# The second layer's experts form the output rows and store them in place of a merge stage

## The chip, the cores and the metric
One Trainium2 chip, one of its cores. The metric is the device time in microseconds (us) of one execution. A core has five engines with instruction streams of their own: TensorE (PE), VectorE (DVE), ScalarE (ACT), GpSimd (POOL) and SyncE (SP). Data moves between the device's memory and the on-chip buffer over 16 DMA engines that SP, ACT and POOL feed; only POOL issues indirect DMAs, whose row addresses come from a tile.

## The reference, cut to what matters
Two layers, each a graph convolution over 106,250 sorted edges followed by a mixture of experts, act on 6250 rows of 256 words. The change touches the end of the second layer's experts. `H` there is a hidden layer of 1024 words, `Wd` has one matrix for each of 8 experts, and each row takes one expert:

```python
H = gelu(xf @ W1 + b1)
probs = softmax(H @ Wg + bg)
assign = argmax(probs, axis=-1)
for e in range(8):
    y = H @ Wd[e] + bd[e]
    out = out + where((assign == e)[:, None], probs[:, e:e+1] * y, 0.0)
return x + out          # x are the rows ahead of the layer norm, xf those behind it
```

## The kernel before, in words
The rows are padded to 6272, 49 tiles of 128 (P). The program is a list of phases. Each phase is a block in which every engine has its own instruction stream, tied to the others by semaphores; at its end all engines drain and meet, its semaphores are cleared, and they meet again (`phase`, `Core.clear` at L131). So phases don't overlap, except for work that is handed into a block as `beside`.

In order: constants are loaded (`load_all`, one SP DMA each); sort keys, layer norm; the first edge stage (`aggregate_edges` with `sort`), in which ScalarE issues one load of edge attributes in each of 464 steps, and in every fourth step (`slot_after`) also one piece of sorting work (`EdgeSort.scalar_slot`, L1438 to L1440) and one DMA that fills part of the dispatched-row arrays `xs` with zeros (`zero_fill`, made in `program`): 32 DMAs of 424 KB for layer one, then 32 of 224 KB for layer two. There are 120 such slots. Then come the dense part, the first layer's experts, the second edge stage, its dense part, and the gate.

Then layer two's experts, the part that the change is about:

- `choose` (L1929) works out on VectorE for each row its probability (`prob`) and its place: a row of `xs[1]`, sorted by expert, each expert's part padded to whole chunks of 128. There are 56 chunks (`CHUNKS1`), 7168 slots for 6272 rows. Slots that no row takes stay zero from the fill.
- `dispatch` (L2039) works in 7 groups of 7 tiles with two buffers. SP loads a group's normed rows `xn3` (L2059, 896 KB), once the stores of the group before the last have landed (semaphore `gone`). POOL copies the places into a tile (L2068), waits for the load and issues 7 indirect stores (L2075), 128 rows of 1 KB each.
- `experts` (L2084) takes the chunks one by one. SP loads a chunk (L2140) as soon as TensorE has transposed the chunk before the last. TensorE transposes it (L2151), multiplies with `w1` (L2164) and then with the chunk's expert `w2` (L2174), three chunks in flight (`stages`). ScalarE applies the gelu (L2191) and issues the store of the result to `ys[1]` (L2197). VectorE copies the transposed rows out of PSUM (L2215) and adds the bias (L2222).
- `rows_pass` (L192) merges, again in 7 groups of 7 tiles: SP loads `x3` (L243), POOL gathers each row's result from `ys[1]` by its place (L252, L257), VectorE multiplies by the probability (L271) and adds `x3` (L279), ScalarE issues the store to `out` (L318).

The first layer uses the same functions with two experts a row, and its merge also prepares the second edge stage.

Of the kernel before, what the change touches and what calls it, by code (L numbers as in the profile page):

```python
# [7 lines left out]
FP32 = mybir.dt.float32  # L8
# [9 lines left out]
P = 128  # L18
D = 256
# [55 lines left out]
REC0 = 2  # L75
REC1 = 3


# [112 lines left out]
@phase  # L191
def rows_pass(c, name, x_in, ys=None, place=None, top=0, prob=None, x_out=None, norm=None, beside=None):  # L192

# [5 lines left out]
    with ExitStack() as ctx:  # L199
# [3 lines left out]
        if ys is not None:  # L203
            r = c.sb(ctx, name + "_r", [P, 2, top, GROUP, D], FP32)
            z = c.sb(ctx, name + "_z", [P, 2, GROUP, D], FP32)
            at = c.sb(ctx, name + "_at", [P, 2, GROUP, top], I32)
            got = [c.sem(f"{name}_got{u}") for u in range(2)]
            stored = [c.sem(f"{name}_stored{u}") for u in range(2)]
            staged = c.sem(name + "_staged")
            partly = c.sem(name + "_partly")  # L210
            added = c.sem(name + "_added")
            per = 16 * GROUP * top
        if norm is not None:
# [24 lines left out]
        @block.sync  # L238
        def _(sp):
            def body(g, u):  # L240
                if old(g, 2):
                    sp.wait_ge(normed if ys is None else added, g - 1)
                sp.dma_start(x[:, u], tiles_view(x_in)[bass.ds(g, 1)].rearrange("o p a d -> p (o a) d")).then_inc(loaded[u], 16)  # L243
            pairs(sp, GROUPS, body)

        if ys is not None:
            @block.gpsimd
            def _(pool):
                def body(g, u):
                    if old(g, 2):  # L250
                        pool.wait_ge(added, g - 1)
                    pool.tensor_copy(at[:, u], place[:, bass.ds(g * GROUP, GROUP)]).then_inc(staged, 1)  # L252
                    pool.wait_ge(staged, g + 1)  # L253
                    pool.sem_inc(passed, 1)  # L254
                    for t in range(GROUP):
                        for k in range(top):
                            pool.indirect_dma_start(  # L257
                                out=r[:, u, k, t], out_offset=None, in_=ys,
                                in_offset=bass.IndirectOffsetOnAxis(ap=at[:, u, t, k:k + 1], axis=0)).then_inc(got[u], 16)
                pairs(pool, GROUPS, body)  # L260
# [1777 lines left out]
@phase  # L2038
def dispatch(c, name, xn, place, top, xs, beside=None):  # L2039

    nc = c.nc
    with ExitStack() as ctx:
        x = c.sb(ctx, name + "_x", [P, 2, GROUP, D], FP32)
# [3 lines left out]
        staged = c.sem(name + "_staged")  # L2047
        passed = c.sem(name + "_passed")
        block = ctx.enter_context(nc.Block())
        if beside is not None:  # L2050
            beside(block)
        per = 16 * GROUP * top

        @block.sync
        def _(sp):
            def body(g, u):
                if not (static(g) and g < 2):
                    sp.wait_ge(gone[u], (g // 2) * per)
                sp.dma_start(x[:, u], tiles_view(xn)[bass.ds(g, 1)].rearrange("o p a d -> p (o a) d")).then_inc(loaded[u], 16)  # L2059
            pairs(sp, GROUPS, body)  # L2060

        @block.gpsimd
        def _(pool):
            def body(g, u):
                if old(g, 2):
                    pool.wait_ge(gone[u], (g // 2) * per)
                    pool.sem_inc(passed, 1)
                pool.tensor_copy(at[:, u], place[:, bass.ds(g * GROUP, GROUP)]).then_inc(staged, 1)  # L2068
                pool.wait_ge(loaded[u], (g // 2) * 16 + 16)
                pool.sem_inc(passed, 1)  # L2070
                pool.wait_ge(staged, g + 1)
                pool.sem_inc(passed, 1)
                for t in range(GROUP):
                    for k in range(top):
                        pool.indirect_dma_start(  # L2075
                            out=xs, out_offset=bass.IndirectOffsetOnAxis(ap=at[:, u, t, k:k + 1], axis=0),
                            in_=x[:, u, t], in_offset=None).then_inc(gone[u], 16)
# [6 lines left out]
def experts(c, name, xs, ys, chunks, expert, ident, hid, w1, b1, w2, b2, beside=None):  # L2084

# [10 lines left out]
    with ExitStack() as ctx:  # L2096
        x = c.sb(ctx, name + "_x", [P, 2, D], FP32)
        x_t = c.sb(ctx, name + "_xt", [P, 2, KD, P], FP32)
        h_t = c.sb(ctx, name + "_ht", [P, 2, kh, P], FP32)
        y = c.sb(ctx, name + "_y", [P, 2, D], FP32)  # L2100
        px = [c.ps(ctx, f"{name}_px{u}", [P, KD, P]) for u in range(2)]
# [79 lines left out]
        def _(act):  # L2181
            def body(s, u):
# [16 lines left out]
            for v in range(2):  # L2199
                act.wait_ge(stored[v], 16 * (chunks // 2))  # L2200

        @block.vector
        def _(dve):
            def body(s, u):
# [37 lines left out]
def const_arrays():  # L2242
# [14 lines left out]
        "node_ids": np.arange(NODES_PAD, dtype=np.int16)[None, :],  # L2257
        "iota": np.arange(UNITS * P, dtype=f)[None, :],
        "earlier": (q[:, None] < q[None, :]).astype(f),
        "ident": np.eye(P, dtype=f),  # L2260
# [17 lines left out]
def program(nc, a, out):  # L2278
    with ExitStack() as ctx:
# [26 lines left out]
        place0 = c.sb(ctx, "place0", [P, TILES, TOP0], I32)  # L2306
        consts = {"ident": ident, "ones": ones, "halves": halves, "bucket": bucket, "earlier": earlier, "node_ids": node_ids, "iota": iota}
        set_const = c.sem("set_const")
# [3 lines left out]
        with ExitStack() as ctx_g:  # L2312
# [5 lines left out]
            with ExitStack() as ctx_c:  # L2318
# [14 lines left out]

                zeros = c.sb(ctx_c, "zeros", [P, CHUNKS0 * D // 128], FP32)
                zeroed = c.sem("fill_zeroed")
                with ExitStack() as ctx_o:
# [79 lines left out]
        with ExitStack() as ctx_f:  # L2416
# [44 lines left out]
```

## Time and profile before

| | us |
|---|---|
| median of 3 runs | 4699.97 (4699.61 to 4708.43) |
| profiled execution, its own time | 4699.98 |
| its span, first to last instruction | 4698.3 |
| TensorE busy in the span | 3307.9 (70%), mean granted clock 0.819 |
| VectorE, POOL, ScalarE busy | 2316.4, 2417.2, 851.7 |

The profile is of one execution. "Busy" leaves out waits, semaphores and the issuing of DMAs by SP and ACT; an indirect DMA on POOL counts as busy while POOL prepares it. Names ending in q (SPq, POOLq) are an engine's sequencer. Starts are us from the span's start, and a group of instructions is named by line, engine, operation and tiles, out<-in. Clock is a share of TensorE's full 2.4 GHz.

### The profile page before, as it was taken

What the parts mean: (1) busy time and instruction counts of PE and PEld (TensorE: products, weight loads), DVE (VectorE), ACT (ScalarE), POOL (GpSimd) and SP (SyncE); (2) the same over time, 40 slices, a digit from 0 to 9 for tenths busy, and PEclk for the clock granted to TensorE, in tenths of its full rate; (3) what the DMA queues carried; (4) which work ended last, traced back from release to release, by engine and by line L of the source; (5) the groups of instructions that cost most, each with busy time, mean ns of one, the idle gap of its engine ahead of it and who ended that gap; (6) DMA issues with size and microseconds to landing.
All of it is one profiled execution on the core that took longest, in us unless ns stands there. A gap on an engine that the chain in (4) does not pass through costs nothing. (4 is left out here: it accounts for less than half of the span.)

```text
span 4698.3 us, 76300 instructions
## 1 busy us (share of the span) xinstructions
PE 3307.9 (70%) x18703; PEld 2533.4 (54%) x18704; DVE 2316.4 (49%) x5257; ACT 851.7 (18%) x2471; POOL 2417.2 (51%) x2251
## 2 busy tenths in 40 slices
PE   5487887878879846099940666666666899739991
PEld 4254554545545735089940344444444689729991
DVE  7677878788873778033334344444444431301112
ACT  0122332333222300023310000000000134313330
POOL 0277777777765669730035777777777200040005
PEclk9688988989999755599975777777777799869995
DMA  2766655544442740322246333333333421331115
GB/s 91 225 162 171 164 146 157 134 130 130 131 109 70 193 134 12 136 68 70 71 139 206 105 105 106 106 106 105 106 106 106 98 81 48 107 122 36 37 35 169
DMA packets 527622, 532.72 MB, mean 113 GB/s; under 512 B 205017, under 2 KB 450442, under 8 KB 526666
## 3 DMA queue, kind: packets, MB, share of 16 engines
q0 software_dynamic: 102880, 262.88, 19.6%
q1 hardware_dynamic: 253856, 138.95, 10.9%
q10 hardware_dynamic: 170698, 128.74, 8.9%
q8 instruction: 74, 1.21, 0.1%
q14 instruction: 114, 0.93, 0.1%
HBM read 406.36 MB, written 123.92 MB: 113 GB/s over the span
## 5 line engine op out<-in xcount | busy, mean ns | idle before, releaser
L1584 POOL DMA_INDIRECT e_rows<-xn,e_rec x832 | 916.8, 1102 | 439.6 <-issue 234.9
L1665 PE MATMUL e_pa<-e_rows,e_pick 128*128 x1928 | 716.5, 528 | 571.1 <-DVE e_pick L1609 552.1
L1584 POOL DMA_INDIRECT e_rows<-y,e_rec x868 | 822.1, 947 | 311.0 <-issue 228.1
L1665 PEld LDWEIGHTS e_pa<-e_rows,e_pick 128*128 128x128 f32 x1928 | 463.2, 260 | 824.1 <-issue 751.7
L1665 PE MATMUL e_pa<-e_msg,e_pick 128*128 128x256 f32 x1856 | 579.9, 439 | 210.5 <-DVE e_msg L1605 208.9
L1665 PEld LDWEIGHTS e_pa<-e_msg,e_pick 128*128 128x128 f32 x1856 | 345.0, 207 | 420.0 <-DVE e_msg L1605 251.2
L1609 DVE TENSOR_SCALAR e_pick<-node_ids,e_rec 128x128 f32 x964 | 294.7, 376 | 481.1 <-SPq L1540 242.8
L2174 PE MATMUL x_po<-w,x_ht 128*128 x1744 | 402.9, 379 | 0.0
L252 POOL COPY m_at<-place 128x14 int32 (+3 forms) x14 | 2.8, 203 | 767.8 <-POOLq L131 767.8
L1357 ACT ACTIVATE so_pick_lo<-iota,so_minus_lo 128x128 bf16<-128x128 f32 x832 | 249.8, 388 | 616.7 <-PE so_py L1372 434.1
L1654 PE MATMUL e_pe<-w_edge,e_attr 64*128 64x256 f32 x1856 | 353.9, 461 | 2.1 <-DVE so_moved L908 2.1
L2174 PEld LDWEIGHTS x_po<-w,x_ht 128*128 128x128 f32 x1744 | 319.1, 190 | 36.8
L1605 DVE TENSOR_TENSOR e_msg<-e_rows,e_pe 128x512 f32<-128x512 f32 x464 | 315.5, 680 | 21.3 <-PE e_pe L1654 20.6
L2222 DVE TENSOR_TENSOR x_y<-x_po,b 128x256 f32<-128x256 f32 x162 | 68.7, 424 | 516.8 <-PE x_po L2174 516.8
L2075 POOL DMA_INDIRECT xs<-d_x,d_at x147 | 284.6, 1936 | 67.2 <-issue 40.2
L1824 POOL DMA_INDIRECT rec<-sorted,dest x224 | 219.2, 979 | 153.9 <-POOLq L131 71.1
L1617 DVE TENSOR_TENSOR agg<-agg,e_pa 128x256 f32 x482 | 200.9, 417 | 180.8 <-PE e_pa L1665 179.3
L1617 DVE TENSOR_TENSOR agg_t<-agg_t,e_pa 128x256 f32 x464 | 194.5, 419 | 146.9 <-PE e_pa L1665 141.7
L596 ACT ACTIVATE o_h<-o_pb,o_b_both 128x128 f32<-128x128 f32 x98 | 30.6, 364 | 1208.3 <-PE o_pb L632 1208.3
L1654 PEld LDWEIGHTS e_pe<-w_edge,e_attr 64*128 64x128 f32 x1856 | 151.0, 199 | 151.9 <-issue 139.0
L1602 DVE TENSOR_TENSOR e_pick<-node_ids,e_rec 128x256 f32 x464 | 196.2, 423 | 68.4 <-issue 37.1
L2068 POOL COPY d_at<-place 128x14 int32 (+3 forms) x14 | 2.8, 203 | 439.1 <-POOLq L131 439.1
(289 smaller groups left out, 4757.3 us busy)
## 6 DMA issues: line engine op xcount, KB each, us to landing
e_attr<-in_attr_pairs ACTq DMA_DIRECT2D x464, 64.0 KB
x_x<-xs SPq DMA_DIRECT2D x162, 128.0 KB
ys<-x_y ACTq DMA_DIRECT2D x162, 128.0 KB
e_rows<-y,e_rec POOLq DMA_INDIRECT x868, 2.7
xs<-zeros ACTq DMA_DIRECT2D x32, 424.0 KB
so_ids<-ids_src ACTq DMA_DIRECT2D x64, 208.0 KB
e_rows<-xn,e_rec POOLq DMA_INDIRECT x832
g_x<-x SPq DMA_DIRECT2D x98, 128.0 KB, 2.1
```

The costliest lines, as they stand in the source:

```text
L1357: last = nc.scalar.activation(self.pick_lo[:, v, j], self.consts["iota"][:, 0:P], ACT.Abs, bias=self.minus_lo[:, h, a:a + 1])
L1584: pool.indirect_dma_start(out=rows[:, u, k], out_offset=None, in_=table, in_offset=bass.IndirectOffsetOnAxis(ap=rb[:, u, k, row_word:row_w ...
L1602: nc.vector.tensor_tensor(pick[:, u % 2], node_ids[:, bass.ds(shift, P)].unsqueeze(1).broadcast_to([P, PAIR, P]), ids[:, :, 1].bitcast(FP3 ...
L1605: nc.vector.tensor_tensor(msg[:, u % 2], rows[:, bass.ds(slot, 1)].rearrange("p o k d -> p (o k) d"), pe_edge[u % 2][:, :, 0:D], ALU.mult) ...
L1609: last = nc.vector.tensor_scalar(pick[:, u % 2, k], node_ids[:, bass.ds(shift, P)], ids[:, k, 0:1].bitcast(FP32), ids[:, k, 2:3].bitcast(F ...
L1617: nc.vector.tensor_tensor(at_tile, at_tile, pa[u % 2][:, 0:D].rearrange("p (k n) -> p k n", k=KD), ALU.add).then_inc(added, 1)
L1654: last = nc.tensor.matmul(pe_edge[u % 2][:, k, 0:D], at[q, u], w_edge[q], start=True, stop=True)
L1665: last = nc.tensor.matmul(pa[u % 2][:, 0:D], pick[:, u % 2, k], moving, start=k == 0, stop=k == PAIR - 1)
L1824: pool.indirect_dma_start(out=self.units, out_offset=bass.IndirectOffsetOnAxis(ap=self.dest[:, g // RANK_BLOCKS, g % RANK_BLOCKS, j:j + 1] ...
L2075: pool.indirect_dma_start(out=xs, out_offset=bass.IndirectOffsetOnAxis(ap=at[:, u, t, k:k + 1], axis=0), in_=x[:, u, t], in_offset=None).t ...
L2174: last = nc.tensor.matmul(po[v][:, 0:D], h_t[:, v, m], w2[:, bass.ds(e, 1), m].rearrange("p o n -> p (o n)"), start=m == 0, stop=m == kh - 1)
L2222: nc.vector.tensor_tensor(y[:, v], po[v][:, 0:D], b2[:, bass.ds(e, 1)].rearrange("p o n -> p (o n)"), ALU.add).then_inc(out_done, 1)
```

## The change
A dispatched row of the second layer becomes 516 words (`WHOLE`): 256 of the normed row, 256 of `x3`, then a row code, the probability and two spare words. `dispatch` loads both sources into one tile, VectorE writes code and probability beside them, and POOL scatters rows of 2064 bytes. The code is 7168 plus the row's number and comes from a constant that a phase of its own loads ahead of the dispatch. `experts` keeps the second half of each row (`kept`), takes as address the larger of the code and the slot's own number (so that empty slots go to the first 7168 rows of a longer output), forms probability times result plus `x3` on VectorE, and POOL stores the rows indirectly into `out`. ScalarE's stores and the last `rows_pass` go. The zero fill is cut otherwise: 53 DMAs of 256 KB and 28 of 516 KB. The first layer's rows stay 256 words wide and take the branches they took (the diff's `in_order` is used by no call).

```diff
+ADDRESSED = D + 4
+WHOLE = 2 * D + 4
...
 def dispatch(...):
+        width = xs.shape[1]
+        sources = top if rows_id is not None else 1
+        x = c.sb(ctx, name + "_x", [P, 2, sources, GROUP, width], FP32)
...
+        parts = [(xn, k, 0) for k in range(sources)] + ([(x_rows, 0, D)] if x_rows is not None else [])
...
-                sp.dma_start(x[:, u], tiles_view(xn)[bass.ds(g, 1)].rearrange("o p a d -> p (o a) d")).then_inc(loaded[u], 16)
+                for rows, k, at_word in parts:
+                    sp.dma_start(x[:, u, k, :, at_word:at_word + D],
+                                 tiles_view(rows)[bass.ds(g, 1)].rearrange("o p a d -> p (o a) d")).then_inc(loaded[u], 16)
...
+            @block.vector
+            def _(dve):
+                def body(g, u):
+                    if not (static(g) and g < 2):
+                        dve.wait_ge(gone[u], (g // 2) * per)
+                    tiles = bass.ds(g * GROUP, GROUP)
+                    word = width - 4
+                    if prob is not None:
+                        nc.vector.tensor_copy(x[:, u, 0, :, word + 1], prob[:, tiles])
+                    for k in range(sources):
+                        last = nc.vector.tensor_copy(x[:, u, k, :, word].bitcast(I32), rows_id[:, tiles, k])
+                    last.then_inc(addressed, 1)
...
 def experts(...):
+        addressed, whole = width >= ADDRESSED, width == WHOLE
+        x = c.sb(ctx, name + "_x", [P, 2, width], FP32)
...
-                    sp.wait_ge(x_turned, n - 1)
+                    sp.wait_ge(noted if addressed else x_turned, n - 1)
+                    if addressed:
+                        sp.wait_ge(x_turned, n - 1)
...
-                if runs(n):
+                if runs(n) and not addressed:
                     act.wait_ge(out_done, n + 1)
                     act.sem_inc(passed, 1)
                     act.dma_start(ys[bass.ds(n * P, P), :], y[:, v]).then_inc(stored[v], 16)
...
+            @block.gpsimd
+            def _(pool):
+                def body(n, u):
+                    pool.wait_ge(out_done, n + 1)
+                    pool.sem_inc(passed, 1)
+                    if old(n, 2):
+                        pool.wait_ge(stored[u], (n // 2) * 16)
+                        pool.sem_inc(passed, 1)
+                    pool.tensor_copy(at[:, u], rows_at[:, bass.ds(n, 1)]).then_inc(staged, 1)
+                    pool.wait_ge(staged, n + 1)
+                    pool.sem_inc(passed, 1)
+                    pool.indirect_dma_start(out=ys, out_offset=bass.IndirectOffsetOnAxis(ap=at[:, u, 0:1], axis=0),
+                                            in_=y[:, u], in_offset=None).then_inc(stored[u], 16)
...
-                    nc.vector.tensor_tensor(y[:, v], po[v][:, 0:D], b2[:, bass.ds(e, 1)].rearrange("p o n -> p (o n)"),
-                                            ALU.add).then_inc(out_done, 1)
+                    with_bias = nc.vector.tensor_tensor(y[:, v], po[v][:, 0:D], b2[:, bass.ds(e, 1)].rearrange("p o n -> p (o n)"), ALU.add)
+                    if whole:
+                        with_bias.then_inc(biased, 1)
+                        dve.wait_ge(biased, n + 1)
+                        dve.wait_ge(noted, n + 1)
+                        nc.vector.scalar_tensor_tensor(y[:, v], y[:, v], kept[:, v, D + 1:D + 2], kept[:, v, 0:D],
+                                                       ALU.mult, ALU.add).then_inc(out_done, 1)
...
+                if runs(s) and addressed:
+                    dve.wait_ge(loaded[u], (s // 2) * 16 + 16)
+                    code = x[:, u, width - 4:width - 3].bitcast(I32)
+                    if whole:
+                        if old(s, 2):
+                            dve.wait_ge(out_done, s - 1)
+                        nc.vector.tensor_copy(kept[:, u], x[:, u, D:])
+                    nc.vector.tensor_scalar(rows_at[:, bass.ds(s, 1)], code, slots[:, bass.ds(s, 1)], None, ALU.max).then_inc(noted, 1)
...
 def program(...):
-        xs = [c.dram(f"xs{i}", [n * P, D], FP32) for i, n in enumerate((CHUNKS0, CHUNKS1))]
-        ys = [c.dram(f"ys{i}", [n * P, D], FP32) for i, n in enumerate((CHUNKS0, CHUNKS1))]
+        xs = [c.dram("xs0", [CHUNKS0 * P, D], FP32), c.dram("xs1", [CHUNKS1 * P, WHOLE], FP32)]
+        ys = [c.dram("ys0", [CHUNKS0 * P, D], FP32)]
...
+        slots = c.sb(ctx, "slots", [P, CHUNKS0], FP32)
...
-                names = ("ident", "halves", "bucket", "earlier", "node_ids", "iota") + tuple(k for k, n in sizes)
+                names = ("ident", "slots", "halves", "bucket", "earlier", "node_ids", "iota") + tuple(k for k, n in sizes)
...
-                zero_fill = [(x.rearrange("(p r) d -> p (r d)", p=P)[:, j * n * D // 32:(j + 1) * n * D // 32].rearrange("p (i m) -> p i m", i=4),
-                              zeros[:, 0:n * D // 128].unsqueeze(1).broadcast_to([P, 4, n * D // 128]))
-                             for x, n in zip(xs, (CHUNKS0, CHUNKS1)) for j in range(32)]
+                zero_fill = [(x.rearrange("(p r) d -> p (r d)", p=P)[:, 2 * j * x.shape[1]:2 * (j + 1) * x.shape[1]].rearrange("p (i m) -> p i m", i=4),
+                              zeros[:, 0:x.shape[1] // 2].unsqueeze(1).broadcast_to([P, 4, x.shape[1] // 2]))
+                             for x, n in zip(xs, (CHUNKS0, CHUNKS1)) for j in range(n // 2)]
...
-            dispatch(c, "d1", rows["xn3"], place, TOP1, xs[1], beside=fetch.finish)
-            experts(c, "x1", xs[1], ys[1], CHUNKS1, expert, ident, HID1, w1, b1, w2, b2)
-            rows_pass(c, "m1", rows["x3"], ys[1], place, TOP1, prob, out)
+            rows_code = c.sb(ctx_f, "rows_code", [P, TILES, TOP1], I32)
...
+            load_all(c, "code", [(rows_code[:], a["rows_code"])])
+            dispatch(c, "d1", rows["xn3"], place, TOP1, xs[1], beside=while_dispatching, rows_id=rows_code, x_rows=rows["x3"], prob=prob)
+            experts(c, "x1", xs[1], out, CHUNKS1, expert, ident, HID1, w1, b1, w2, b2, slots=slots)
```

## Rows read from the trace of the kernel before

**Rows 1.** The page: the span, and the chain that ended last, by line.
```profile
span 4698.3 us, 76300 instructions
...
POOL m_r L257 1%; DMA m_r<-ys,m_at 0%; DVE m_r L271 0%; DVE m_z L279 0%; POOL m_at L252 0%; POOLq L199 0%; POOLq L94 0%; POOLq L253 0%; POOLq L254 0%; POOLq L131 0%
```

**Rows 2.** Windows: stretch, us; busy PE, PEld, DVE, ACT, POOL; PEclk, DMA share, GB/s.
```profile
4111.86:4190.66 78.80, 0.00 (x0) 0.00 (x0) 0.00 (x0) 0.00 (x0) 48.62 (x56) 0.50 0.48 163
4190.66:4604.40 413.74, 408.43 (x2800) 381.71 (x2800) 44.91 (x112) 128.96 (x449) 0.00 (x0) 0.99 0.11 36
4604.40:4698.30 93.90, 0.00 (x0) 0.00 (x0) 28.35 (x14) 0.00 (x0) 62.30 (x56) 0.50 0.62 205
```

**Rows 3.** Timeline, second dispatch: start, duration, engine, line, operation [idle before <- releaser].
```profile
4111.86 55.10 SPq L2059 DMA_DIRECT2D d_x<-xn  x7
...
4118.16 1.01 POOL L2075 DMA_INDIRECT xs<-d_x,d_at  x1 [6.08 <-DMA d_x<-xn]
...
4126.78 0.20 POOL L2068 COPY d_at<-place 128x7 int32<-128x7 int32 x1
...
4183.34 0.96 POOL L2075 DMA_INDIRECT xs<-d_x,d_at  x1 [0.30 <-issue]
4190.66 45.57 SPq L2140 DMA_DIRECT2D x_x<-xs  x10
...
4192.66 0.29 PEld L2151 LDWEIGHTS x_px<-ident,x_x 128*128 128x128 f32 x2 [92.24 <-DMA x_x<-xs]
```

**Rows 4.** Timeline, end of the experts and start of the merge.
```profile
4601.25 0.42 DVE L2222 TENSOR_TENSOR x_y<-x_po,b 128x256 f32<-128x256 f32 x1 [3.02 <-PE x_po L2174]
4604.45 0.19 POOL L252 COPY m_at<-place 128x7 int32<-128x7 int32 x1 [420.15 <-POOLq L131]
...
4605.63 1.00 POOL L257 DMA_INDIRECT m_r<-ys,m_at  x1 [0.99 <-POOL m_at L252]
...
4615.97 2.03 DVE L271 TENSOR_TENSOR m_r<-m_r,prob 128x1792 f32<-128x1792 f32 x1 [14.30 <-DMA m_r<-ys,m_at]
4616.43 2.39 POOL L257 DMA_INDIRECT m_r<-ys,m_at  x1 [0.30 <-issue]
```

**Rows 5.** Drains at the ends of the dispatches and of the merge: min/median/max ns, first and last start.
```profile
L2042 POOLq DRAIN  x2: 4062/6063/8064, 1994.1 to 4185.9; - x2
...
L199 ACTq DRAIN  x1: 8/8/8, 4697.5 to 4697.5; - x1
```

**Rows 6.** POOL's indirect stores: both dispatches' rows (98 and 49), then sort records.
```profile
L2075 POOL DMA_INDIRECT xs<-d_x,d_at x147: 956/960/144251, 1721.2 to 4183.3; - x147
...
L1824 POOL DMA_INDIRECT rec<-sorted,dest x42: 954/958/1409, 2003.6 to 2058.1; - x42
```

**Rows 7.** DMA, 4111 to 4190: GB/s in 40 slices, then packets, MB, share.
```profile
GB/s 2 204 373 339 77 133 66 133 66 113 372 301 77 66 132 333 331 81 52 156 389 251 131 14 212 391 182 133 26 321 376 108 98 66 129 71 133 66 0 0
...
q1 hardware_dynamic: 6384, 6.42, 26.0%
q0 software_dynamic: 2352, 6.43, 21.9%
```

**Rows 8.** SP's loads of groups 2 and 3 in the second dispatch.
```profile
L2059 SPq DMA_DIRECT2D d_x<-xn x2: 382/385/388, 4128.4 to 4138.0; - x2
```

**Rows 9.** First edge stage: the fill's issues up to three times, then the edge attributes' loads.
```profile
L1440 ACTq DMA_DIRECT2D xs<-zeros x5: 455/456/465, 186.8 to 244.9; - x5
...
L1440 ACTq DMA_DIRECT2D xs<-zeros x33: 455/456/468, 186.8 to 538.8; - x33
...
L1440 ACTq DMA_DIRECT2D xs<-zeros x61: 455/457/1479, 186.8 to 828.4; - x61
...
L1565 ACTq DMA_DIRECT2D e_attr<-in_attr_pairs x464: 334/339/1739, 184.9 to 1382.8; - x155
```

**Rows 10.** First dispatch: POOL's first store, and VectorE's costliest pass meanwhile (busy, mean | idle).
```profile
1721.21 144.25 POOL L2075 DMA_INDIRECT xs<-d_x,d_at  x1 [10.76 <-DMA d_x<-xn]
...
L1882 DVE TENSOR_TENSOR dg_weighted<-dg_tile,deg 128x2400 bf16<-128x2400 bf16 x49 | 68.5, 1398 | 0.0
```

More of the change, by code:

```diff
@@ L191, in rows_pass @@
 @phase
-def rows_pass(c, name, x_in, ys=None, place=None, top=0, prob=None, x_out=None, norm=None, beside=None):
+def rows_pass(c, name, x_in, ys=None, place=None, top=0, prob=None, x_out=None, norm=None, beside=None, in_order=False):
     nc = c.nc
@@ L211, in rows_pass @@
             added = c.sem(name + "_added")
-            per = 16 * GROUP * top
+            per = 16 * top if in_order else 16 * GROUP * top
         if norm is not None:
@@ L243, in body @@
                 sp.dma_start(x[:, u], tiles_view(x_in)[bass.ds(g, 1)].rearrange("o p a d -> p (o a) d")).then_inc(loaded[u], 16)
+                if in_order:
+                    for k in range(top):
+                        sp.dma_start(r[:, u, k], tiles_view(ys[k])[bass.ds(g, 1)].rearrange("o p a d -> p (o a) d")).then_inc(got[u], 16)
             pairs(sp, GROUPS, body)
-        if ys is not None:
+        if ys is not None and not in_order:
             @block.gpsimd
@@ L2038, in dispatch @@
 @phase
-def dispatch(c, name, xn, place, top, xs, beside=None):
+def dispatch(c, name, xn, place, top, xs, beside=None, rows_id=None, x_rows=None, prob=None):
     nc = c.nc
     with ExitStack() as ctx:
-        x = c.sb(ctx, name + "_x", [P, 2, GROUP, D], FP32)
+        width = xs.shape[1]
+        sources = top if rows_id is not None else 1
+        x = c.sb(ctx, name + "_x", [P, 2, sources, GROUP, width], FP32)
         at = c.sb(ctx, name + "_at", [P, 2, GROUP, top], I32)
@@ L2047, in dispatch @@
         staged = c.sem(name + "_staged")
+        addressed = c.sem(name + "_addressed")
         passed = c.sem(name + "_passed")
@@ L2058, in body @@
                     sp.wait_ge(gone[u], (g // 2) * per)
-                sp.dma_start(x[:, u], tiles_view(xn)[bass.ds(g, 1)].rearrange("o p a d -> p (o a) d")).then_inc(loaded[u], 16)
+                for rows, k, at_word in parts:
+                    sp.dma_start(x[:, u, k, :, at_word:at_word + D],
+                                 tiles_view(rows)[bass.ds(g, 1)].rearrange("o p a d -> p (o a) d")).then_inc(loaded[u], 16)
             pairs(sp, GROUPS, body)
+        if rows_id is not None:
+            @block.vector
[10 more added lines that the diff above has]
+                    last.then_inc(addressed, 1)
+                nc.vector.memset(x[:, :, :, :, width - 4:], 0.0).then_inc(addressed, 1)
+                dve.wait_ge(addressed, 1)
+                pairs(dve, GROUPS, body)
         @block.gpsimd
@@ L2068, in body @@
                 pool.tensor_copy(at[:, u], place[:, bass.ds(g * GROUP, GROUP)]).then_inc(staged, 1)
-                pool.wait_ge(loaded[u], (g // 2) * 16 + 16)
+                pool.wait_ge(loaded[u], ((g // 2) * 16 + 16) * len(parts))
                 pool.sem_inc(passed, 1)
+                if rows_id is not None:
+                    pool.wait_ge(addressed, g + 2)
+                    pool.sem_inc(passed, 1)
                 pool.wait_ge(staged, g + 1)
@@ L2076, in body @@
                             out=xs, out_offset=bass.IndirectOffsetOnAxis(ap=at[:, u, t, k:k + 1], axis=0),
-                            in_=x[:, u, t], in_offset=None).then_inc(gone[u], 16)
+                            in_=x[:, u, k if sources > 1 else 0, t], in_offset=None).then_inc(gone[u], 16)
             pairs(pool, GROUPS, body)
@@ L2083, in experts @@
 @phase
-def experts(c, name, xs, ys, chunks, expert, ident, hid, w1, b1, w2, b2, beside=None):
+def experts(c, name, xs, ys, chunks, expert, ident, hid, w1, b1, w2, b2, beside=None, slots=None):
     nc = c.nc
@@ L2096, in experts @@
     with ExitStack() as ctx:
-        x = c.sb(ctx, name + "_x", [P, 2, D], FP32)
+        width = xs.shape[1]
+        addressed, whole = width >= ADDRESSED, width == WHOLE
+        x = c.sb(ctx, name + "_x", [P, 2, width], FP32)
         x_t = c.sb(ctx, name + "_xt", [P, 2, KD, P], FP32)
         h_t = c.sb(ctx, name + "_ht", [P, 2, kh, P], FP32)
+        if addressed:
+            rows_at = c.sb(ctx, name + "_rows_at", [P, chunks], I32)
+            at = c.sb(ctx, name + "_at", [P, 2, 1], I32)
+            noted = c.sem(name + "_noted")
+            staged = c.sem(name + "_staged")
+        if whole:
+            kept = c.sb(ctx, name + "_kept", [P, 2, D + 4], FP32)
+            biased = c.sem(name + "_biased")
         y = c.sb(ctx, name + "_y", [P, 2, D], FP32)
@@ L2198, in _ @@
             stages(act, body)
-            for v in range(2):
-                act.wait_ge(stored[v], 16 * (chunks // 2))
+            if not addressed:
+                for v in range(2):
+                    act.wait_ge(stored[v], 16 * (chunks // 2))
+        if addressed:
+            @block.gpsimd
[8 more added lines that the diff above has]
+                    pool.wait_ge(staged, n + 1)
+                    pool.sem_inc(passed, 1)
+                    pool.indirect_dma_start(out=ys, out_offset=bass.IndirectOffsetOnAxis(ap=at[:, u, 0:1], axis=0),
+                                            in_=y[:, u], in_offset=None).then_inc(stored[u], 16)
+                pairs(pool, chunks, body)
+                for v in range(2):
+                    pool.wait_ge(stored[v], 16 * (chunks // 2))
         @block.vector
@@ L2221, in body @@
                         dve.wait_ge(stored[v], (n // 2) * 16)
-                    nc.vector.tensor_tensor(y[:, v], po[v][:, 0:D], b2[:, bass.ds(e, 1)].rearrange("p o n -> p (o n)"),
-                                            ALU.add).then_inc(out_done, 1)
+                    with_bias = nc.vector.tensor_tensor(y[:, v], po[v][:, 0:D], b2[:, bass.ds(e, 1)].rearrange("p o n -> p (o n)"), ALU.add)
[5 more added lines that the diff above has]
+                                                       ALU.mult, ALU.add).then_inc(out_done, 1)
+                    else:
+                        with_bias.then_inc(out_done, 1)
+                if runs(s) and addressed:
+                    dve.wait_ge(loaded[u], (s // 2) * 16 + 16)
+                    code = x[:, u, width - 4:width - 3].bitcast(I32)
+                    if whole:
+                        if old(s, 2):
+                            dve.wait_ge(out_done, s - 1)
+                        nc.vector.tensor_copy(kept[:, u], x[:, u, D:])
+                    nc.vector.tensor_scalar(rows_at[:, bass.ds(s, 1)], code, slots[:, bass.ds(s, 1)], None, ALU.max).then_inc(noted, 1)
             stages(dve, body)
@@ L2258, in const_arrays @@
         "iota": np.arange(UNITS * P, dtype=f)[None, :],
+        "rows_code": (CHUNKS1 * P + np.arange(TILES)[None, :, None] * P + q[:, None, None]).astype(np.int32),
+        "slots": (np.arange(CHUNKS0)[None, :] * P + q[:, None]).astype(f),
         "earlier": (q[:, None] < q[None, :]).astype(f),
@@ L2306, in program @@
         place0 = c.sb(ctx, "place0", [P, TILES, TOP0], I32)
-        consts = {"ident": ident, "ones": ones, "halves": halves, "bucket": bucket, "earlier": earlier, "node_ids": node_ids, "iota": iota}
+        consts = {"ident": ident, "ones": ones, "halves": halves, "bucket": bucket, "earlier": earlier, "slots": slots, "node_ids": node_ids, "iota": iota}
         set_const = c.sem("set_const")
@@ L2332, in _ @@
                         dve.wait_ge(set_const, 2)
-                zeros = c.sb(ctx_c, "zeros", [P, CHUNKS0 * D // 128], FP32)
+                zeros = c.sb(ctx_c, "zeros", [P, WHOLE // 2], FP32)
                 zeroed = c.sem("fill_zeroed")
@@ L2456 @@
            for k, v in arrays.items()}
-    out = nc.dram_tensor("out", (NODES_PAD, D), FP32, kind="ExternalOutput").ap()
+    out = nc.dram_tensor("out", (CHUNKS1 * P + NODES_PAD, D), FP32, kind="ExternalOutput").ap()
     program(nc, aps, out)
     result = run(nc, [{"in_" + k: v for k, v in arrays.items()}], core_ids=[0])
-    return np.asarray(result.results[0]["out"])[:NODES]
+    return np.asarray(result.results[0]["out"])[CHUNKS1 * P:CHUNKS1 * P + NODES]
```

3 lines of the change are left out of this document (added).

## The prediction

> **What bounds the kernel now.** I read the windows by stage first, then the timelines of the last three stages, then the queues and drains around them. The span is 4698.3 us [rows 1]: stages that follow one another with a barrier between, so a change is worth what the stage it touches gains or loses. The last three are the second layer's dispatch, its experts, and the merge [rows 2]. The merge takes 93.9 us, TensorE and ScalarE compute nothing in it, and the chain that ended last lies in it: POOL issuing 49 indirect gathers, one after another [rows 1, 2]. The experts stage is TensorE's: 408 of 414 us busy at a granted clock of 0.99 (2.4 GHz), 7.3 us for each of 56 chunks [rows 2]. In the dispatch POOL sets the pace: 49 indirect stores in 66.1 us, while the DMA engines are 48% busy [rows 2, 3]. A measurement of this kernel can tell about 0.2% (9 us) from no change.
>
> **What goes.** The last result of the experts is written at 4601.25 + 0.42 = 4601.67 and the span ends at 4698.3 [rows 1, 4]: 96.6 us, with 49 gathers, 7 loads of x, 7 stores and 14 VectorE passes in them. Put back at that place: one fused multiply-add on VectorE, priced as its neighbour of the same shape at 0.42, with 0.2 for two semaphores (0.6); POOL's copy of the addresses and the gap to its DMA, 4604.45 to 4605.63, 1.2; the DMA's issue, 1.0 [rows 4]; from the end of a phase's last issue (4184.30) to POOL's drain (4185.9), 1.6 [rows 3, 5]; the drain; and the way out, 0.8 (ScalarE's last drain at 4697.5 to the end) [rows 1, 5].
>
> The drain is a term that is easily missed. POOL leaves a phase through a drain that took 8.06 us after the first dispatch's 98 indirect stores and 4.06 after the second's 49 [rows 5, 6]: 82 to 83 ns for each. The merge has such a drain too, under its last VectorE passes. The experts stage will have 56 of POOL's DMAs and nothing behind them: 56 x 83 ns = 4.6 us (0 if a drain were owed only where DMAs are issued in quick succession; two rows on one line through zero speak for the count). Put back: 0.6 + 1.2 + 1.0 + 1.6 + 4.6 + 0.8 = 9.8, so **86.8 us** are gained.
>
> **The dispatch.** Each of its 7 groups now loads two sources (the normed rows and x) and scatters rows of 2064 bytes instead of 1024. POOL's price for an issue does not follow the row: stores of sort records, a few words a row, take 0.958, those of 1024 bytes 0.960 [rows 6]. A group's 7 take 8.6 (4118.16 to 4126.78), and 66.1 - 7 x 8.6 leaves 1.0 between groups: 9.6 a group [rows 3], which stays. The DMA engines do not. In a window of 79 us the loads took 26.0% and the scatter 21.9% of 16 engines [rows 7]: 20.5 us for 7 loads (2.93 each) and 17.3 for 7 groups of stores (2.47 each), 5.4 of 9.6. After: 2 x 2.93 = 5.87 and 2.47 x 2.016 = 4.98, together 10.85 a group. That is over POOL's 9.6, so the engines become the bound, and there are two buffers only. A buffer's turn is 8.6 of issuing, 1.6 until SP issues the next load (4126.78 to 4128.4), some 1.6 of latency (the experts' first load took 2.0, of which its 128 KB are 0.4 at 2.93 for 896), and the load, 5.87 alone and up to 10.85 if all stores of the other buffer share it [rows 3, 8]: 17.7 to 22.7 for two groups. I take the upper end, 11.3 a group, since the other buffer's stores run for nearly the whole load: 1.7 x 6 = 10.3. The first group's second load adds 2.9 and the last, longer store 0.4: **+13.6**. Ends: 1 (POOL keeps the pace) and 41 (rival B). VectorE's words for address and probability are few, written while a load is under way, at no cost unless POOL waits for them (then one pass, under 0.42, a group).
>
> Ahead of it stands a new phase that loads the address codes on SP: an issue of 0.4 and a landing of 2.0 at most, by the experts' first load, and a turn of phases as at the end, 0.8 [rows 3, 5, 8]: **+3.2** (2 to 4).
>
> **The experts' loop.** TensorE's work does not change. Each chunk adds to VectorE a fused pass, a copy of 260 words and a one-word maximum, each at most 0.42 by the bias pass of 256 [rows 4], to the two passes of that length it has: at most 2.1 of 7.3. SP's load of chunk n+2 now waits for the copy of chunk n, which stands on VectorE behind the bias of chunk n-2; so it is issued some 1.7 us into a chunk's turn instead of 0.4, and TensorE wants it at the next turn, 5.6 later. The first such load took 2.0 and moves twice the bytes (0.4 more): cover some 3 us, and nothing else is queued on SP. POOL needs copy, gap and issue, 2.2 of 7.3, and the store's buffer is wanted two turns later. ScalarE loses 56 store issues. So 0 in the loop, **+0.4** at its start. If the cover were short, each microsecond missing would cost 56.
>
> **The zero fill.** The second layer's slots grow from 7.34 to 14.79 MB (56 x 128 rows), 7.45 more; 64 issues become 81, beside the first edge stage. The price is read from the pace of that stage, where the fill is issued every fourth step. 28 such intervals took 293.9 us with 424 KB in each (244.9 to 538.8) and 289.6 with 224 KB (538.8 to 828.4); the 55 from there to the last step took 554.4 (828.4 to 1382.8), nearly all without a fill, 282.2 for 28 [rows 9]. So 11.7 us for 12.2 MB, 7.4 for 6.4 MB, 4.3 for the difference of 5.7: 0.75 to 1.2 us per MB. The late steps may be quicker for other reasons, so I take 0.8: **+6** (0 to 9). One more constant costs SP an issue at the start, 0.4 [rows 8]: **+0.4**.
>
> **Sum.** -86.8 + 3.2 + 13.6 + 0.4 + 6.0 + 0.4 = -63.2. The profiled execution's own time is 4699.98, 1.7 above its span and equal to the median of the runs to 0.01: 4636.8, say **4637 us**.
>
> **Rivals.**
> A. The dispatch stays POOL's. For: slices of its window reach 391 GB/s [rows 7], so the engines can do more than their mean price says, and a row twice as long may cost less than twice. Against: the two-buffer turn. Dispatch +1, fill 0: 4699.98 - 86.8 + 3.2 + 1.0 + 0.4 + 0.4 = **4618**.
>
> B. The longer rows scatter dearer. They begin on no even kilobyte, in the tile as in memory; no row shows such a store. At twice the price per byte a group's stores take 9.96, with the loads 15.8: (15.8 - 9.6) x 6 + 3.3 = 41 in place of 13.6: **4664**. In the Trainium skill, "DMA: Bandwidth & Descriptors", section "How a descriptor splits into AXI transactions", a read that does not start on a 256-byte boundary fetches from the boundary below it. By that rule alone a 2064-byte row is an estimated 6% dearer (128 unused bytes on the mean): 1 or 2 us on the sum, not 27; no run here shows it.
>
> C. The other side: VectorE starves POOL in the experts' loop. An indirect store that began at 1721.21 lasted 144.25 us while VectorE ran 49 rounds of passes with two inputs in SBUF, back to back [rows 10]. In the merge the gather of 4616.43, beside such a pass, took 2.39 instead of the 1.00 of the first [rows 4]. The change puts a pass with two SBUF inputs, and a copy, beside every POOL store. Were POOL's turn to grow from 2.2 past 7.3 us a chunk, TensorE would wait for its stores; at 7.3 + 63.2/56 = 8.4 the gain is gone, and at 9.0 the time is 4637 + 1.7 x 56 = **4732**. Against: VectorE is busy 45 of 414 us there [rows 2], some 115 at most after, so a pause comes in every chunk. In the Trainium skill, "SBUF — State Buffer", section "Who interferes with whom", a two-port copy holds the ports that POOL writes descriptors through, while a tensor-tensor pass was not seen to stall such a DMA. The rows differ: tensor-tensor passes held both of these. By the page the copy alone would hold POOL, by the rows the fused pass too; both are under 1 us a chunk.
>
> **Numbers.** My sum 0.57 (its own range 4626 to 4648), A 0.18, B 0.20, C 0.05, of which 0.03 is slower by over 0.2% and 0.02 within. The range runs from A's time to most of B's: 4619 to 4659. Faster 0.95, same 0.02, slower 0.03.
>
> **What would show it.** No stage after the experts, which end in POOL's drain of some 4.6 us; loads of the dispatch spaced 11 us instead of 9.6, a first wait of 9 instead of 6.1, a DMA share near 0.9; a chunk still every 7.3 us with TensorE waiting for no load; the first edge stage some 6 us longer. I am wrong if the dispatch stays at 79 us (A) or takes 115 and more (B), if TensorE in the experts waits for x or POOL's stores take microseconds (C), or if the first edge stage moves by 15 us.

## The result, and the profile after

The changed kernel takes 4651.1 us (median of 3 runs, 4644.52 to 4655.0) against 4699.97: a ratio of 0.989 (95%: 0.986 to 0.991), faster by 49 us. The forecast was 4637 in a range of 4619 to 4659, so direction and range held, and 14 us of the expected 63 did not come. The narrower range that the prediction gave its own sum, 4626 to 4648, was missed by 3 us.

The span of the profiled execution is 49.1 shorter, and it splits by stage. The first row ends where `choose` ends (4110.96 before, 4121.65 after), the last begins where the last bias pass ends.

| stage | before, us | after, us | difference | forecast |
|---|---|---|---|---|
| all ahead of the dispatch | 4110.96 | 4121.65 | +10.7 | +6.4 |
| loading the codes | 0.90 | 3.44 | +2.5 | +3.2 |
| dispatch, first load to the experts' first load | 78.8 | 101.4 | +22.6 | +13.6 |
| experts, to the end of the last bias pass | 411.0 | 412.7 | +1.7 | +0.4 |
| what follows | 96.6 | 10.0 | -86.6 | -86.8 |

The page of the changed kernel, its span and the chain that ended last by line:

```profile
span 4649.2 us, 76917 instructions
...
PE x_ph L2207 4%; PE x_po L2217 4%; PE x_px L2194 0%; DMA x_x<-xs 0%; POOL out L2258 0%; DVE x_y L2289 0%; DVE x_y L2284 0%; SPq L2183 0%; POOL x_at L2255 0%; POOLq L96 0%; POOLq L2253 0%; DVEq L2284 0%; POOLq L2255 0%; POOLq L2257 0%; POOLq L2254 0%
```

POOL's gathers, which ended the chain in [rows 1], are gone; the chain now runs through TensorE in the experts, with POOL's last store at its end.

Windows of the changed kernel, dispatch and experts (columns as in [rows 2]):

```profile
4125.09:4226.49 101.40, 0.00 (x0) 0.00 (x0) 2.00 (x15) 0.00 (x0) 48.60 (x56) 0.50 0.76 254
4226.49:4639.19 412.70, 409.27 (x2800) 382.72 (x2800) 95.48 (x279) 128.98 (x449) 64.21 (x110) 0.99 0.17 53
```

POOL is busy 48.6 us in the dispatch, as in [rows 2], though the stage is 22.6 longer: it waits. The DMA engines are busier (0.76 against 0.48), yet not full. The experts are still TensorE's; the 64 us of POOL and the 51 more of VectorE lie beside it.

Timeline of the changed kernel's dispatch (columns as in [rows 3]):

```profile
4122.54 0.33 SPq L2315 DMA_DIRECT2D rows_code<-in_rows_code  x1
...
4125.09 0.38 SPq L2069 DMA_DIRECT2D d_x<-xn  x1
...
4133.68 1.01 POOL L2106 DMA_INDIRECT xs<-d_x,d_at  x1 [8.37 <-issue]
...
4142.29 0.20 POOL L2096 COPY d_at<-place 128x7 int32<-128x7 int32 x1
...
4144.83 0.38 SPq L2069 DMA_DIRECT2D d_x<-xn  x1
4144.91 0.17 DVE L2084 COPY d_x<-rows_code 128x7 int32 x1
...
4151.87 0.20 POOL L2096 COPY d_at<-place 128x7 int32 x1
4157.11 0.17 DVE L2082 COPY d_x<-prob 128x7 f32 x1 [12.02 <-DMA xs<-d_x,d_at]
4157.14 0.37 SPq L2069 DMA_DIRECT2D d_x<-xn  x1
...
4157.78 0.98 POOL L2106 DMA_INDIRECT xs<-d_x,d_at  x1 [5.71 <-DVE d_x L2084]
...
4166.35 0.20 POOL L2096 COPY d_at<-place 128x7 int32 x1
...
4170.58 0.38 SPq L2069 DMA_DIRECT2D d_x<-xn  x1
...
4178.44 0.20 POOL L2096 COPY d_at<-place 128x7 int32 x1
...
4184.09 0.37 SPq L2069 DMA_DIRECT2D d_x<-xn  x1
...
4185.35 0.98 POOL L2106 DMA_INDIRECT xs<-d_x,d_at  x1 [6.71 <-issue]
...
4193.93 0.20 POOL L2096 COPY d_at<-place 128x7 int32 x1
4195.62 0.98 POOL L2106 DMA_INDIRECT xs<-d_x,d_at  x1 [1.50 <-issue]
...
4197.46 0.38 SPq L2069 DMA_DIRECT2D d_x<-xn  x1
...
4218.30 0.96 POOL L2106 DMA_INDIRECT xs<-d_x,d_at  x1 [0.30 <-issue]
...
4226.49 5.55 SPq L2183 DMA_DIRECT2D x_x<-xs  x4
...
4229.23 1.50 PE L2194 MATMUL x_px<-ident,x_x 128*128 128x128 f32 x4 [116.93 <-DMA x_x<-xs]
```

One turn can be followed here. POOL has issued the second group's stores at 4151.87; they land at 4157.11, 5.2 us later (VectorE's write into the buffer had waited for them), and only then is the buffer loaded anew (4157.14). The load of the other buffer, issued at 4144.83, is there at about 4157.7, 12.9 later, when POOL goes on. (The row puts POOL's wait down to VectorE, but VectorE had written code and probability of this group by 4145.1, so the load is what was left to wait for.) Issuing a group's stores took 8.6 in both kernels; loads now follow every 12.3 to 13.5 us instead of 9.6.

Queues of the changed kernel from 4125 to 4226 (packets, MB, share of 16 engines):

```profile
q1 hardware_dynamic: 12768, 12.85, 42.0%
q0 software_dynamic: 3920, 12.95, 33.9%
```

The stores took 33.9% of 101 us, 34.2 us for 12.95 MB (2.64 us per MB); in [rows 7] it is 17.3 for 6.43 (2.69). A byte in a row of 2064 bytes took no more of the engines' time than one in a row of 1024.

The end of the changed kernel, timeline, and then POOL's drain by its line (columns as in [rows 5]):

```profile
4638.77 0.42 DVE L2284 TENSOR_TENSOR x_y<-x_po,b 128x256 f32<-128x256 f32 x1 [2.51 <-PE x_po L2217]
4639.23 0.48 DVE L2289 SCALAR_TENSOR_TENSOR x_y<-x_y,x_kept 128x256 f32<-128x256 f32 x1
4640.15 0.18 POOL L2255 COPY x_at<-x_rows_at 128x1 int32 x1 [1.46 <-DVE x_y L2289]
4641.15 0.98 POOL L2258 DMA_INDIRECT out<-x_y,x_at  x1 [0.81 <-POOL x_at L2255]
...
L2127 POOLq DRAIN  x1: 4634/4634/4634, 4643.8 to 4643.8; - x1
```

Fused pass, copy, gap, issue, landing, drain, way out: 10.0 us from the end of the bias pass, and nearly half is the drain.

The tile `x_y` in the experts of the changed kernel (min/median/max ns, first and last start):

```profile
L2289 DVE SCALAR_TENSOR_TENSOR x_y<-x_y,x_kept x56: 483/485/489, 4244.6 to 4639.2; 128x256 f32<-128x256 f32 x56
L2258 POOL DMA_INDIRECT out<-x_y,x_at x56: 980/981/983, 4246.4 to 4641.1; - x56
...
DMA to landing us min/median/max: 2.4/2.5/2.8
```

Every store takes 0.98 us to issue and lands within 2.8: VectorE's new passes hold none of POOL's stores here.

### The profile page after: what moved, and what is told of

Read it like the earlier page. It is cut to its first block and busy times, and to the rows that moved or that the text cites. A ratio compares the mean times of both kernels' runs of the same rounds, so it can differ in the third digit from the quotient of the medians.

```text
span 4649.2 us, 76917 instructions
## 1 busy us (share of the span) xinstructions
PE 3304.4 (71%) x18703; PEld 2534.2 (55%) x18704; DVE 2340.2 (50%) x5426; ACT 851.8 (18%) x2471; POOL 2424.5 (52%) x2307
## 5 line engine op out<-in xcount | busy, mean ns | idle before, releaser
L2194 PE MATMUL x_px<-ident,x_x 128*128 128x128 f32 x324 | 63.1, 277 | 252.3 <-DMA x_x<-xs 252.2
```

## The experiments

All stage times below, and of both kernels for comparison. The edge stage goes from the first load of edge attributes to the first transposition behind it (`fd_pt`), the others as above; each is read from one profiled execution.

| kernel | fill of the second layer, MB | edge stage | dispatch | experts | rest | span |
|---|---|---|---|---|---|---|
| before | 7.3 | 1226.8 | 78.8 | 411.0 | 96.6 | 4698.3 |
| before, again (e7) | 7.3 | 1232.0 | 78.5 | 410.7 | 95.4 | 4701.3 |
| after | 14.8 | 1236.7 | 101.4 | 412.7 | 10.0 | 4649.2 |
| after, again (e8) | 14.8 | 1241.7 | 102.3 | 411.9 | 9.9 | 4652.6 |
| three buffers (e1) | 14.8 | 1229.4 | 84.1 | 411.4 | 10.0 | 4624.0 |
| one source (e2) | 14.8 | 1235.5 | 82.5 | 412.1 | 9.9 | 4627.7 |
| even rows (e3) | 16.5 | 1242.5 | 100.5 | 412.9 | 10.0 | 4651.7 |
| fill twice (e4) | 29.6 | 1245.8 | 99.7 | 411.7 | 10.0 | 4651.7 |
| x gathered late (e5) | 7.5 | 1228.4 | 79.1 | 411.7 | 14.4 | 4620.5 |
| codes early too (e6) | 7.5 | 1232.0 | 78.6 | 411.0 | 14.5 | 4617.3 |

### Three buffers in the dispatch (e1)

```diff
-        x = c.sb(ctx, name + "_x", [P, 2, sources, GROUP, width], FP32)
+        x = c.sb(ctx, name + "_x", [P, bufs, sources, GROUP, width], FP32)
...
-                if not (static(g) and g < 2):
-                    sp.wait_ge(gone[u], (g // 2) * per)
+                if not (static(g) and g < bufs):
+                    sp.wait_ge(gone[u], (g // bufs) * per)
```

> The changed kernel with three buffers in the second dispatch instead of two, its 7 groups written out. The dispatch (SP's first load to the experts' first load) took 78.8 us before and 101.4 after the change, with the DMA engines 76% busy. Theory (the turn of two buffers: stores that share the engines with a load land late, and the next load waits for them): the engines fill up, groups follow every 10.9 to 11.5 us, the dispatch takes 87 to 92 us and the whole about 11 us less than the changed kernel. Rival (the engines, or the long rows, set 13.3 us a group whatever the buffers): 98 us or more.

The dispatch takes 84.1 us, below even the 87 of the theory. The kernel takes 4628.1 us (2 runs), a ratio to before of 0.985 (0.983 to 0.988) and 23 under the changed kernel where about 11 were expected: 17 by the dispatch, and some 7 by an edge stage that the edit does not touch. Window of this kernel's dispatch, then of its middle, and queues:

```profile
4118.58:4202.65 84.07, 0.00 (x0) 0.00 (x0) 1.68 (x15) 0.00 (x0) 48.61 (x56) 0.50 0.89 307
4146.77:4187.07 40.30, 0.00 (x0) 0.00 (x0) 0.77 (x6) 0.00 (x0) 27.76 (x32) 0.50 1.05 366
```

```profile
q1 hardware_dynamic: 12768, 12.85, 48.3%
q0 software_dynamic: 3920, 12.95, 40.8%
```

The same bytes go at 307 GB/s instead of 254, with the engines 89% busy instead of 76. Timeline of the same kernel, where POOL begins its second, third and fourth group, and its first stores of the fourth and sixth:

```profile
4136.16 0.20 POOL L2104 COPY d_at<-place 128x7 int32<-128x7 int32 x1
...
4145.75 0.20 POOL L2104 COPY d_at<-place 128x7 int32<-128x7 int32 x1
...
4151.45 0.37 SPq L2077 DMA_DIRECT2D d_x<-xn  x1
...
4155.33 0.20 POOL L2104 COPY d_at<-place 128x7 int32<-128x7 int32 x1
4157.16 0.98 POOL L2114 DMA_INDIRECT xs<-d_x,d_at  x1 [1.62 <-DMA d_x<-x]
...
4177.48 0.98 POOL L2114 DMA_INDIRECT xs<-d_x,d_at  x1 [1.96 <-DMA d_x<-x]
```

The copies are 9.6 us apart, POOL's own pace. The second group's stores still land late, 5.7 us after POOL is done with them (4145.75 to 4151.45), but with a third buffer POOL does not wait for that. So the 17 us that e1 takes off the stage were the turn of two buffers, not the longer rows. The DMA engines are close behind: in the middle four groups, 10.1 us each, their share is 1.05 by the profile's count, so they are full, and the fourth and sixth group wait 0.8 and 1.1 us more than POOL's usual 0.8 for their load. e1 also writes the 7 groups out; the loop by itself costs nothing that shows, since the kernel before runs it at 9.6 us a group.

### One source in the dispatch (e2)

```diff
-            dispatch(..., rows_id=rows_code, x_rows=rows["x3"], prob=prob)
+            dispatch(..., rows_id=rows_code, x_rows=None, prob=prob)
```

> The changed kernel whose second dispatch loads the normed rows alone (the x half of each row is set to zero once, so the residual is left out of the output); rows scattered are still 2064 bytes. Theory (loads and stores together overfill the turn): with one load of 896 KB a group the engines have 2.9 + 5.0 = 7.9 us of work in POOL's 9.6, the groups go back to 9.6 us and the dispatch takes 80 to 84 us. Rival (2064-byte rows are dear to store): groups stay above 11 us, the dispatch above 90.

82.5 us, as the turn of two buffers has it: with one load a group instead of two, and the long stores unchanged, most of the loss is gone. One run, 4629.7 us; its output lacks `x3`.

### Rows of 2304 bytes (e3)

```diff
-WHOLE = 2 * D + 4
+TAIL = 64
+WHOLE = 2 * D + TAIL
```

> The changed kernel with dispatched rows of 2304 bytes, nine times 256, so that each begins on a 256-byte boundary, instead of 2064. Theory (bytes and the two-buffer turn): 12% more bytes in the scatter, groups 0.3 to 0.8 us longer, the dispatch 103 to 107 us; the zero fill grows by 1.7 MB, so the first edge stage by 1 to 3 us. Rival (rows off the boundary are what costs): the dispatch falls below 98 us in spite of the bytes.

100.5 us, which is what neither expected. The queue of the stores (4131 to 4232):

```profile
q0 software_dynamic: 3920, 14.45, 37.2%
```

That is 14.45 MB in 37.2% of 101 us, 2.60 us per MB against 2.64: no price of the uneven start can be told. The 12% of added bytes did not lengthen the turn by anything that can be told either: three kernels with the change's dispatch as it is (after, e4, e8) take 99.7 to 102.3. That much of my theory's size was wrong.

### The fill of the second layer twice (e4)

```diff
-                             for x, n in zip(xs, (CHUNKS0, CHUNKS1)) for j in range(n // 2)]
+                             for x, n in zip(xs + [c.dram("spare", [CHUNKS1 * P, WHOLE], FP32)],
+                                             (CHUNKS0, CHUNKS1, CHUNKS1)) for j in range(n // 2)]
```

> The changed kernel that also fills a spare array as large as the second layer's dispatched rows with zeros: 14.8 MB and 28 issues more, 109 of 120 slots used. The first edge stage with its turn to the next (first load of edge attributes to the first transpose of the dense part) took 1226.8 us before and 1236.6 after. Theory (price per byte): at the 0.8 us per MB of the prediction 12 us more, at the 1.3 that the change itself shows 20 us more. Rival (it is the finer cut of the first layer's fill, or chance from run to run, not bytes): under 5 us more.

The edge stage takes 1245.8, 9.1 more than in the first profile of after, and 4.1 more than in the second: below both theories by the first, under the rival's 5 by the second, so it decides nothing alone; it led to e7 and e8.

### Both kernels once more (e7, e8)

> The kernel before, unchanged, for a second profile: how far the first edge stage (first load of edge attributes to the first transpose of the dense part, 1226.8 us in the first profile) moves by itself. Theory (the fill's bytes cost 0.6 to 1.3 us per MB): within 3 us of 1226.8, under every profile with the change's fill (1229.4 to 1236.7 so far). Rival (chance): above 1230.

> The changed kernel, unchanged, for a second profile: first edge stage 1236.7 us and dispatch 101.4 in the first. Theory: the stage between 1229 and 1238; the dispatch within 2 us of 101.4, since its two-buffer turn repeats. Rival for the dispatch (chance in the DMA queues): a spread of over 4 us.

Both edge stages missed what was expected, by 2 to 4 us: e7 took 1232.0, as its rival (chance) had it, and e8 1241.7, while e8's dispatch came back within 1 us of after's. The rows are the first transposition of before, the first load and transposition of after, then of e7, then of e8:

```profile
L1738 PE MATMUL fd_pt<-ident,agg_t x98: 272/273/473, 1411.7 to 1502.6; 128*128 128x128 f32 x98
```

```profile
L1570 ACTq DMA_DIRECT2D e_attr<-in_attr_pairs x464: 333/340/1488, 184.7 to 1391.0; - x155
...
L1743 PE MATMUL fd_pt<-ident,agg_t x98: 272/273/472, 1421.4 to 1513.2; 128*128 128x128 f32 x98
```

```profile
L1565 ACTq DMA_DIRECT2D e_attr<-in_attr_pairs x464: 333/339/1234, 184.9 to 1386.6; - x155
...
L1738 PE MATMUL fd_pt<-ident,agg_t x98: 272/273/477, 1416.9 to 1508.7; 128*128 128x128 f32 x98
```

```profile
L1570 ACTq DMA_DIRECT2D e_attr<-in_attr_pairs x464: 333/339/1186, 185.1 to 1396.5; - x155
...
L1743 PE MATMUL fd_pt<-ident,agg_t x98: 272/273/473, 1426.8 to 1518.6; 128*128 128x128 f32 x98
```

This stage varies by up to 12 us between profiles of an equal fill (1229.4 to 1241.7 for 14.8 MB), so no single pair of profiles prices the fill. Means do, roughly: 1229.8 over the four profiles with 7.3 to 7.5 MB, 1235.8 over the four with 14.8. That is +6.0, give or take some 3 by their spread, for 7.4 MB; e4 adds 10.0 for 14.8 more. The two pairs of before and after alone differ by 9.9 and 9.7, so a higher price is not ruled out. It goes by the bytes more than by the number of issues: e5 and e6 have the change's 81 issues and before's bytes, and take 1228.4 and 1232.0.

### x gathered in the experts (e5), the codes loaded early (e6)

Rows of 260 words again: normed row, code, probability. POOL gathers `x3` for a chunk in the experts, while TensorE multiplies. e6 also moves the load of the codes to where the next weights are fetched.

```diff
-WHOLE = 2 * D + 4
+WHOLE = D + 4
...
+                        nc.vector.tensor_scalar(rows_from[:, bass.ds(s, 1)], code, float(CHUNKS1 * P), 0.0, ALU.subtract, ALU.max)
...
+                        pool.indirect_dma_start(out=kept[:, u, 0:D], out_offset=None, in_=x_rows,
+                                                in_offset=bass.IndirectOffsetOnAxis(ap=source[:, u, 0:1], axis=0)).then_inc(brought[u], 16)
```

> The changed kernel with x left out of the dispatched rows (260 words, 1040 bytes: normed row, code, probability); instead POOL gathers each chunk's 128 rows of x in the experts' loop, by the code, two turns before VectorE needs them. So the dispatch moves before's bytes and the experts have 112 indirect DMAs of POOL's instead of 56. Theory: the dispatch is back at POOL's 9.6 us a group and takes 78 to 82 us (101.4 after the change); POOL has 4.5 us of work in each chunk's 7.3, so the experts' 411 to 413 us stay; POOL's drain counts its DMAs, so it takes 9.3 us (112 x 83 ns) and the time from the last bias pass to the end is 14.7 instead of 10.0; the fill is 7.4 MB smaller. In all 18 to 28 us under the changed kernel. Rivals: the drain is one per phase (stays 4.6); VectorE's passes hold POOL (the experts take over 425).

> As the run before (x gathered in the experts' loop), and the address codes are loaded with the prefetch in the second edge stage, so that the phase that loads them goes. Theory: the turn from the last step of the choosing to the dispatch's first load falls from 3.6 us to 0.9, all else as in that run: 2.7 us less. This is the version that should beat both kernels: 4618 to 4630 us. Rival (the phase was hidden behind the tail of the weights' transfer): no gain, the dispatch's first wait grows by as much.

e5's dispatch is back at 79.1 us and the experts stand at 411.7. It takes 4620.0 us (2 runs), 0.983 of before (0.981 to 0.985) and 31 under the changed kernel, more than the 18 to 28 expected; by the spans it is 28.7, of which the edge stage, with its own variation, gives 8.3. POOL in e5's experts (busy, mean ns | idle before), then its drain:

```profile
L2264 POOL DMA_INDIRECT out<-x_y,x_at x56 | 55.7, 996 | 47.7 <-POOL x_at L2261 46.0 <-DVE x_rows_at L2316 1.7
L2272 POOL DMA_INDIRECT x_kept<-x,x_source x56 | 55.7, 995 | 46.2 <-POOL x_source L2269 45.3 <-DVE x_rows_at L2316 0.9
```

```profile
L2127 POOLq DRAIN  x1: 9207/9207/9207, 4610.5 to 4610.5; - x1
```

The second indirect DMA costs the chunk nothing that can be told: it lies beside TensorE. It shows at the end alone, where the drain has doubled from 4.63 to 9.21 us with twice the DMAs, 82 to 83 ns for each.

e6 takes 4617.4 us (median of 4 runs, 4615.67 to 4620.87), 0.983 of before (0.981 to 0.985), the fastest of these. It lies 2.6 below e5 and 0.6 below the range expected. By the trace the phase is worth 2.5: from the last step of the choosing to the dispatch's first load it is 0.89 us, 3.42 in e5, and the dispatch did not grow (78.6, 79.1). By the times of the runs alone it can't be told, for the two intervals overlap.

## Why the prediction was right, and what it missed

**The merge and what is put back: right.** -86.6 measured, -86.8 forecast. The drain of 56 x 83 ns = 4.6 took 4.63, and e5's 112 DMAs took 9.21 in the same 412 us; that it goes by the count, at 128 rows a DMA, is shown.

**The codes' phase: right.** 2.5 for 3.2.

**The dispatch: the right mechanism, its size too small.** This is the step that missed: +22.6 for +13.6. Of the 22.6, the first load's +2.9 came as 8.37 - 6.08 = +2.3, and the last stores' +0.4 as 7.23 - 6.36 = +0.9 (from the end of the last issue to the experts' load). The rest is the pace, first to last issue of POOL: 84.6 us for 65.2, +19.4 where 10.3 stood. The forecast of a turn was 8.6 + 1.6 + (1.6 + 10.85) = 22.7 for two groups; measured, loads of one buffer follow each other by 25.8 to 27.0. The term "1.6 until SP issues the next load" was read where a buffer's stores had the engines nearly to themselves [rows 3, 7]. Here a load of 1.8 MB runs beside them, and they took 2.5, 5.3, 4.2, 5.7 and 3.5 us to land (from POOL's copy behind them to the next load); only the first of these groups, with 2.5, had no load beside it at its end. The load then took 11.5 to 14.8 us from its issue to POOL's first store, where 1.6 + 10.85 = 12.4 stood. I had put the sharing into the load alone; it lengthens both halves of the turn, and the landing, priced at 1.6, was the half that was short. That the engines "become the bound" was wrong for this kernel: they are 76% busy with two buffers. With three it holds in the middle of the stage, where the engines are full and a group takes 10.1 us, not far from the 10.85 added up; the two groups before it go at POOL's 9.6. In the Trainium skill, "DMA: Bandwidth & Descriptors", section "SWDGE vs HWDGE vs iDMA", a DMA engine takes turns between the queues fed by GpSimd and those fed by SP; stores that land late while a load runs agree with it, though no run here separates that from other ways of sharing.

**The fill: right as far as it can be told.** +6.0, give or take 3, by the means of four profiles each, for +6 forecast; that the two agree to a tenth is luck. The pair that made up the result shows +9.9; whether the 4 above the mean are chance or price stays open. They account for about 4 of the 14 us missed, the dispatch for 9, the experts for 1. The constant's 0.4 did not show (the stage starts at 184.7 against 184.9).

**The experts: nearly right.** TensorE's pace stayed. Of the +1.7, 0.7 is the first load (2.7 us from issue to TensorE's first matmul, 2.0 before [rows 3]); the rest is within what profiles of this stage differ by (411.4 to 412.9 with long rows).

**Rival A (the dispatch stays POOL's)** did not happen in this kernel, but e5 and e6 do it, with 79 us, and e2 and e1 come near, with 82.5 and 84.1. One more buffer, or less to load, leads there.

**Rival B (long rows scatter dearer)** did not happen: 2.64 us per MB against 2.69, and the stage falls to 84.1 with the same long rows in e1. By the rule of the Trainium skill that the prediction names ("DMA: Bandwidth & Descriptors", section "How a descriptor splits into AXI transactions") they would be an estimated 6% dearer. The runs show 2.60 for e3's rows, whose length is a multiple of 256 bytes, against 2.64, and 2.69 for rows of 1024: a dearer start of 6% does not show.

**Rival C (VectorE starves POOL)** did not happen either: 0.98 us for each of 56 stores. But it was not put to the test: both kinds of pass do run, 0.49 and 0.30 us a chunk, ahead of POOL's DMA and not beside it. In the trace 55 of the 56 stores have no VectorE pass beside them, and one has a copy out of PSUM. VectorE and POOL of the changed kernel in the middle of the experts, two answers of the timeline:

```profile
4404.23 0.49 DVE L2289 SCALAR_TENSOR_TENSOR x_y<-x_y,x_kept 128x256 f32<-128x256 f32 x1
4404.82 0.29 DVE L2299 COPY x_kept<-x_x 128x260 f32<-128x260 f32 x1
...
4406.16 0.98 POOL L2258 DMA_INDIRECT out<-x_y,x_at  x1 [0.81 <-POOL x_at L2255]
```

The copy ends at 4405.11, a microsecond before the DMA begins. So the rule that the prediction names from the Trainium skill, "SBUF — State Buffer", section "Who interferes with whom", is neither borne out nor refuted here.

## What to carry to other kernels

Where a loop loads and stores through the same DMA engines with two buffers, price the whole turn: issue, landing and reload, with landing and reload both stretched by each other. If the turn exceeds the pace of the engine that feeds it, one more buffer can win most of the loss back without a byte less (here 17 of 23 us; half the bytes to load won 19). Better still, bring bulky data in where the engines idle: the same x gathered in the experts cost 4.6 us of drain and nothing else that can be told.

A stage whose own time varies by 12 us between profiles prices an edit of 6 only by means over several profiles with the same edit, and with four of each still only to some 3 us.

## What the runs showed that was not expected

POOL's drain at a phase's end goes by the number of indirect DMAs that it issued: 4.63 us for 56 spread over 412 us, 9.21 for 112, though only the last of them can still have been under way. The kernel before has a longer one, at the end of its merge with 49 gathers:

```profile
L199 POOLq DRAIN  x1: 14220/14220/14220, 4676.9 to 4676.9; - x1
```

It begins while POOL is still preparing gathers, of which the last ends at 4685.4. From there to the drain's end it is 5.7 us; behind the 49 stores of the second dispatch it is 1.6 + 4.06 = 5.7 as well [rows 3, 5]. So a long drain in a trace can be the rest of the issuing. Where no VectorE pass with two inputs runs beside it [rows 4, 10], the issue of one costs 0.96 to 1.0 us whether a row has 1024, 1040, 2064 or 2304 bytes.
